# A two-layer graph network on one core: the last block's output rows are rectified in step six and turned in steps nine and ten, the last bias addition changes engine, and two loads of the second layer are issued behind its first gathers

**Profiler page.** The page is one execution under the profiler, slowest core; times in us unless marked ns, Lnnn a source line. Parts: engine busy times, 40 slices in busy tenths (PEclk is TensorE's granted clock), DMA queues, the critical chain, the costliest instruction groups (busy, mean ns, idle before and its releaser), DMA issues.

```text
span 1976.6 us, 26582 instructions
## 1 busy us (share of the span) xinstructions
PE 1895.0 (96%) x8276; PEld 1540.9 (78%) x8276; DVE 1474.5 (75%) x2931; ACT 790.6 (40%) x1348; POOL 340.1 (17%) x305
## 2 busy tenths in 40 slices
PE   7899999999999999999999999999999998699999
PEld 5677877878778787787877878778787787588887
DVE  6786786777777768777686776867868675687886
ACT  4434343353433434434434344343433444233232
POOL 1102021120210202202012021120211202422220
PEclk9999999999999999999999999999999998899999
DMA  5302132121321213212232122221222215678883
GB/s 178 115 25 72 50 113 72 45 71 50 113 72 46 72 51 113 71 46 70 65 99 72 47 73 69 92 71 49 76 75 73 71 26 161 203 268 293 290 276 139
DMA packets 130659, 199.36 MB, mean 101 GB/s; under 512 B 8859, under 2 KB 49835, under 8 KB 130256
## 3 DMA queue, kind: packets, MB, share of 16 engines
q1 hardware_dynamic: 120870, 177.45, 26.7%
q0 software_dynamic: 9600, 20.51, 3.5%
q10 hardware_dynamic: 42, 0.02, 0.0%
HBM read 125.45 MB, written 83.46 MB: 106 GB/s over the span
## 4 chain that ended last, share of the span: by engine, by line
PE 58%; DVE 19%; ACT 11%; issue 11%; DVEq 0%; DMA 0%; ACTq 0%; SPq 0%; POOL 0%; POOLq 0%
PE out_bank L283 13%; PE out_bank L284 13%; PE out_bank L285 13%; DVE ht L897 5%; PE hid_bank L283 5%; PE hid_bank L285 5%; PE hid_bank L284 5%; DVE sum_bank L922 3%; ACT h L277 2%; DVE nodes_stat L234 2%; ACT hid_bank L741 2%; ACT hid_hi L745 2%; ACT hn L277 2%; PE sum_bank L1213 2%; DVE hid_lo L935 2%
## 5 line engine op out<-in xcount | busy, mean ns | idle before, releaser
L283 PE MATMUL out_bank<-w_hi,hid_hi 128*128 128x512 f32 x936 | 370.1, 395 | 10.0 <-DVE hid_lo L935 6.5
L283 PE MATMUL hid_bank<-g_hi,w_hi 128*128 128x512 f32 (+1 forms) x960 | 370.2, 386 | 1.6 <-DVE g_lo L927 0.9
L935 DVE TENSOR_TENSOR hid_lo<-hid_bank,hid_hi 128x512 fp32r<-128x512 f32 x236 | 162.0, 687 | 279.2 <-ACT hid_hi L745 237.7
L284 PE MATMUL hid_bank<-g_lo,w_hi 128*128 128x512 f32 (+1 forms) x960 | 370.1, 386 | 0.0
L285 PE MATMUL hid_bank<-g_hi,w_lo 128*128 128x512 f32 (+1 forms) x960 | 369.6, 385 | 0.0
L284 PE MATMUL out_bank<-w_lo,hid_hi 128*128 128x512 f32 x936 | 365.3, 390 | 0.0
L285 PE MATMUL out_bank<-w_hi,hid_lo 128*128 128x512 f32 x936 | 365.2, 390 | 0.0
L741 ACT ACTIVATE hid_bank<-hid_bank,b_col 128x512 f32<-128x512 f32 x240 | 156.5, 652 | 204.7 <-PE hid_bank L285 204.5
L735 ACT ACTIVATE g_hi<-sum_bank 128x512 fp32r<-128x512 f32 x240 | 141.1, 599 | 206.7 <-DVE sum_bank L922 206.6
L283 PEld LDWEIGHTS out_bank<-w_hi,hid_hi 128*128 128x128 f32 x936 | 176.1, 188 | 60.3 <-DVE hid_lo L935 20.5
L897 DVE STREAM_TRANSPOSE ht<-h 32x512 f32<-32x512 f32 x304 | 213.5, 702 | 4.5
(11 more groups left out here) (199 smaller groups left out, 2565.3 us busy)
## 6 DMA issues: line engine op xcount, KB each, us to landing
turned<-turned SPq DMA_DIRECT2D x20, 1024.0 KB, 8.8
h<-in_x SPq DMA_DIRECT2D x19, 1024.0 KB, 5.2
res<-in_x SPq DMA_DIRECT2D x19, 1024.0 KB, 5.3
normed<-hn SPq DMA_DIRECT2D x19, 1024.0 KB, 4.3
mid<-res SPq DMA_DIRECT2D x19, 1024.0 KB, 4.3
turned<-turned SPq DMA_DIRECT2D x76, 256.0 KB, 4.0
res<-mid SPq DMA_DIRECT2D x19, 1024.0 KB, 6.3
out<-res SPq DMA_DIRECT2D x19, 1024.0 KB, 6.2
```

The source lines that it names most:

```text
L283: pe.matmul(bank, s_hi, m_hi, start=start, stop=False)
L284: pe.matmul(bank, s_hi, m_lo, start=False, stop=False)
L935: dve.tensor_tensor(lo, hid_bank[s % 2][:, 0:BN], hi.bitcast(F32), ALU.subtract)\
```

**Old kernel.**

| | before |
|---|---|
| time, median of 3 runs (range) | 1978.33 us (1977.07 to 1979.38) |
| the profiled execution's own time | 1978.15 us |
| its span | 1976.6 us |
| TensorE busy | 1895.0 us (96%) |
| VectorE busy | 1474.5 us (75%) |
| ScalarE busy | 790.6 us (40%) |
| GpSimd busy | 340.1 us (17%) |
| TensorE busy in 800 to 880, 880 to 960 and 960 to 1040 us | 78.26, 78.25 and 78.29 us of 80 |
| TensorE busy in 1650 to 1690 us, and granted clock | 32.58 us of 40, 0.96 |
| TensorE busy in 1690 to 1740 us, and granted clock | 38.65 us of 50, 0.83 |

**Reference program.**

```python
h = maximum(layernorm(x), 0)                     # x: 10000 x 512, fp32
out = h @ W_self + b_self
for r in range(3):                               # 2500 edges, three relations
    agg = segment_sum(h[src] * (edge_type == r), dst)
    out += maximum((h + agg) @ W1[r] + b1[r], 0) @ W2[r] + b2[r]
x = x + out
h = maximum(layernorm(x), 0)                     # second layer
deg = 1 + number of incoming edges; dinv = 1 / sqrt(deg)
agg = segment_sum over edges and self loops of (h @ W_gcn)[src] * dinv[src] * dinv[dst]
x = x + (agg + b_gcn) @ W_dense + b_dense
```

**Patch.** ScalarE's rectification of the last block's rows stood in two parts behind the first sums of relation one and ahead of step three; now it stands in one piece between steps six and seven. VectorE's four transposes stood ahead of step six and behind step nine; now two stand ahead of step ten and two behind it. In the last block they move behind step seven. GpSimd's `finish` and `residual` stand together behind the gather numbered 3b+3. The last block's addition of `bias2` goes from GpSimd to VectorE, between the low parts of the fused matrix. SyncE waits for the gather of tile R-1 before it issues the loads `load_turned1(1, 1)` and `load1(1, 1)`.

```diff
--- before.py
+++ after.py
@@ -463,6 +463,7 @@
                     body(NB - 2 * TURN + i, NB // TURN - 2 + i // TURN, i % TURN, 2 * TURN - i)
 
             res_in, stored, finished = sem("res_in"), sem("stored"), sem("finished")
+            last_biased = sem("last_biased")
             normed_out, turned_made, turned_out = sem("normed_out"), sem("turned_made"), sem("turned_out")
             indexed, gathers = sem("indexed"), sem("gathers")
             t_done, t_copied = sem("t_done"), sem("t_copied")
@@ -555,9 +556,10 @@
                     for j, k in enumerate(TAIL):
                         sp.wait_ge(outs.ready, J * NB + j + 1)
                         sp.dma_start(tail_rows(normed, j), h[0:k, j, :]).then_inc(normed_out, 16)
+                    sp.wait_ge(rows1[R - 1].gathered, 16)
                     load_turned1(1, 1)
                     load1(1, 1)
-                    sp.wait_ge(finished, NB)
+                    sp.wait_ge(last_biased, len(TAIL))
                     for j, k in enumerate(TAIL):
                         sp.dma_start(tail_rows(mid, j), res[0:k, j, :]).then_inc(stored, 16)
                     store_turned(NB - 1, turned_last)
@@ -625,7 +627,7 @@
                                 pool.wait_ge(slots_stored, 16 * (k + 1))
                                 pool.sem_inc(tables_free, 1)
 
-                    def gather(w, first=False, residual_of=None):
+                    def gather(w, first=False, between=None):
 
                         pool.wait_ge(rows.ready, w + 1)
                         pool.wait_ge(more.done, KC * (rounds * w) + 1)
@@ -638,8 +640,8 @@
                                                 bounds_check=last_row, oob_is_err=False).then_inc(rows.gathered, 16)
                         if first:
                             store_rounds()
-                        if residual_of is not None:
-                            residual(residual_of)
+                        if between:
+                            between()
                         more.on_gpsimd(pool, rounds, w, (g_ready, KC * (w + 1)), last_row)
 
                     def residual(b):
@@ -651,7 +653,7 @@
 
                     def finish(b):
 
-                        pool.wait_ge(outs.ready, J * (b + 2) if b is not NB - 1 else J * NB + len(TAIL))
+                        pool.wait_ge(outs.ready, J * (b + 2))
                         pool.wait_ge(biases_copied, 2)
                         pool.tensor_tensor(res[:, :, :], res[:, :, :],
                                            bias2[:, :].unsqueeze(1).to_broadcast([P, J, D]), ALU.add).then_inc(finished, 1)
@@ -659,12 +661,16 @@
                     gather(0, True)
                     gather(1)
                     gather(2)
-                    gather(3, residual_of=0)
+                    gather(3, between=lambda: residual(0))
                     gather(4)
+
+                    def exchange(b):
+                        finish(b - 1)
+                        residual(b)
+
                     with pool.Fori(1, NB - 1) as b:
                         gather(R * b + 2)
-                        finish(b - 1)
-                        gather(R * b + 3, residual_of=b)
+                        gather(R * b + 3, between=lambda: exchange(b))
                         gather(R * b + 4)
                     gather(R * NB - 1)
                     finish(NB - 2)
@@ -700,7 +706,6 @@
                     pool.wait_ge(normed_out, 16 * (NB + len(TAIL)))
                     gather1(0, 0)
                     gather1(1, 1)
-                    finish(NB - 1)
                     for r in range(R):
                         more1.on_gpsimd(pool, rounds, r, (u_ready, KC), last_row)
                     turns(pool, body1)
@@ -750,16 +755,10 @@
                             act.wait_ge(tables_done, 1)
                             high_part(act, 3)
                         summed(R * b + 1, 1, 0, (self_done, b + 1))
-                        if not head:
-                            act.wait_ge(normed_out, 16 * b)
-                            act.wait_ge(turned_made, J * b)
-                            outs.relu_on_scalar(act, b - 1, hn, res, (0, 1))
                         hidden(b, 2)
                         summed(R * b + 1, 1, 1, None)
                         more.on_scalar(act, rounds, R * b + 1, sum_bank, g_hi[1])
                         rows.stats_on_scalar(act, R * b + 2)
-                        if not head:
-                            outs.relu_on_scalar(act, b - 1, hn, res, (2, 3))
                         hidden(b, 3)
                         rows.split_on_scalar(act, R * b + 2)
                         if head:
@@ -779,6 +778,10 @@
                         hidden(b, 6)
                         if head:
                             high_part(act, 6)
+                        else:
+                            act.wait_ge(normed_out, 16 * b)
+                            act.wait_ge(turned_made, J * b)
+                            outs.relu_on_scalar(act, b - 1, hn, res)
                         hidden(b, 7)
                         if more_blocks:
                             rows.stats_on_scalar(act, R * (b + 1))
@@ -991,13 +994,13 @@
                             low_part(dve, 5)
                         summed(R * b + 2, 2, 1)
                         more.on_vector(dve, rounds, R * b + 2, sum_bank, g_hi[2], g_lo[2])
-                        if not head:
-                            dve.wait_ge(turned_out, 16 * Q * b)
-                            turn_normed(b - 1, hn, turned, range(2) if more_blocks else range(J))
                         hidden(b, 6)
                         if more_blocks:
                             turn(b + 1, SQUARES[0:7])
                         hidden(b, 7)
+                        if not more_blocks:
+                            dve.wait_ge(turned_out, 16 * Q * b)
+                            turn_normed(b - 1, hn, turned, range(J))
                         if head:
                             one_hot(hot_p, iota_p, P, prt).then_inc(hots_ready, 1)
                         if more_blocks:
@@ -1016,10 +1019,13 @@
                         if more_blocks:
                             transposed(b + 1, 0)
                             if not head:
+                                dve.wait_ge(turned_out, 16 * Q * b)
+                                turn_normed(b - 1, hn, turned, range(2))
+                        hidden(b, 10, not more_blocks)
+                        if more_blocks:
+                            transposed(b + 1, 1)
+                            if not head:
                                 turn_normed(b - 1, hn, turned, range(2, J))
-                        hidden(b, 10, not more_blocks)
-                        if more_blocks:
-                            transposed(b + 1, 1)
                             summed_add(R * (b + 1), 0)
                         hidden(b, 11, not more_blocks)
                         if more_blocks:
@@ -1192,6 +1198,10 @@
                         body(b, True)
                     body(NB - 1, False)
                     for m in range(KC):
+                        if m == 2:
+                            dve.wait_ge(outs.ready, J * NB + len(TAIL))
+                            for j in range(len(TAIL)):
+                                dve.tensor_tensor(res[:, j, :], res[:, j, :], bias2[:, :], ALU.add).then_inc(last_biased, 1)
                         dve.wait_ge(fused_high, m + 1)
                         dve.tensor_tensor(ws_lo[:, m, :], u_bank[m][:, :], ws_hi[:, m, :].bitcast(F32), ALU.subtract)\
                             .then_inc(fused_ready, 1)
```

More of the change, by code:

```diff
@@ L1018, in body @@
                             if not head:
-                                turn_normed(b - 1, hn, turned, range(2, J))
+                                dve.wait_ge(turned_out, 16 * Q * b)
+                                turn_normed(b - 1, hn, turned, range(2))
                         hidden(b, 10, not more_blocks)
@@ L1022, in body @@
                             transposed(b + 1, 1)
+                            if not head:
+                                turn_normed(b - 1, hn, turned, range(2, J))
                             summed_add(R * (b + 1), 0)
```

**After the run.** Change in run time: -0.42%.

| | before | after |
|---|---|---|
| time, median of 5 runs (range) | 1978.33 us (1977.07 to 1979.38) | 1969.87 us (1968.45 to 1971.60) |
| ratio, 95% interval | | 0.9958 (0.9944 to 0.9973) |
| profiled execution: its own time, span | 1978.15, 1976.6 us | 1971.60, 1970.1 us |
| TensorE, VectorE, GpSimd busy | 1895.0, 1474.5, 340.1 us | 1891.3, 1509.7, 343.8 us |
| waits of TensorE recorded from 140 to 1600 us | 30.0 us | 27.9 us |

The kernel became 8.5 us faster; it was forecast 15 us slower. To follow where, one mark a block helps: ScalarE's small square root for a block's output rows (`outs_root`), once a block at the same place in the work. All positions are from the profiled executions, in us; these two differ by 6.5 us, the medians by 8.5.

The account below looks back on a forecast made before the run. The prediction took TensorE, busy for 96% of the span, to bound the kernel. Its sum was 1978 + 18 (looped blocks) - 3 (between the layers) = 1993 us, between 1946 and 2008.

Parts of the forecast that it names:

- That VectorE's stretched split makes TensorE wait, and that this wait vanishes: Looped blocks, before the second half of relation two's sums: VectorE's split takes 2.60 us, not 0.69; the wait vanishes, -25 us.
- What that wait is worth, 1.6 us a block: Looped blocks: 1.6 us a block won, from -25 us for the wait and -4 us for short waits on the split.
- That GpSimd's second addition would fall on VectorE's subtraction of `ht` and `g_hi` and hold it: Looped blocks: addition from about 941.3 to 945.9 us meets the subtraction begun at 941.42, which would end near 947.1.
- What that costs, 2.6 us a block: Steps ten and eleven: low part ready at 949.0, wanted about 948; step eleven's 1.5 us late; 2.6 us lost a block.
- +18: The 18 looped blocks: 2.6 us lost against 1.6 us won, +1.0 us a block, +18 us in all.
- Between the layers, -3 us: Between the layers: bias addition moved -5 us, loads behind the first gathers 1 us gain, late dense weights about +3 us.
- The strongest way to the other side: Looped blocks: the second addition does not hold g_lo<-ht,g_hi, or misses it; only the gain stays, about 1948 us.

**Why the prediction was wrong.**

**The main cause.** The kernel was forecast 15 us slower, at 1993 us, and became 8.5 us faster, 1978.33 to 1969.87 us (ratio 0.9958, 0.9944 to 0.9973), mainly because the 18 looped blocks became 0.37 us shorter each (81.70 to 81.33 us, 6.7 us in all). That small number is the difference of two large ones. Moving the rectification behind step six takes away a wait that cost 2.5 us a block, and makes one that costs 2.1: with the second of GpSimd's two additions cut from 512 to 8 columns, so that it holds nobody, a block takes 79.16 us and the kernel 1930.2 us; with the addition whole and the four transposes moved from steps nine and ten to the block's end it takes 79.2 us and 1936.87 us. In neither does TensorE wait inside these blocks. Against 79.2, 81.70 is 2.5 too long and 81.33 is 2.1; the old wait was not taken away by itself in any run. Between the end of block 18 and the end of the kernel the change gains nothing by the traces: the kernel after leads by 6.9 us, then by 6.5.

**That VectorE's stretched split makes TensorE wait, and that this wait vanishes: right.** The split of the gathered rows fell from 2.60 us to 0.69 us, and the waits of 25.5 and 4.5 us that hung on it went to zero.

**What that wait is worth, 1.6 us a block: wrong; this is the term of the sum that was mis-sized the most.** It is 2.5 us by the block's length. The forecast took it from the recorded waits, and 1.67 us a block is all that the trace records of them, 30.0 us in 18 blocks. But a matmul of this kernel is recorded as busy for 0.39 us while the next one starts 0.23 us behind it. Before the change TensorE's starts at the larger wait were these:

```profile
914.76 0.39 PE L285 MATMUL out_bank<-w_hi,hid_lo 128*128 128x512 f32 x1
916.57 0.72 PE L1213 MATMUL sum_bank<-rows_select,rows_xr 128*128 128x512 f32 x2 [1.42 <-DVE g_lo L927]
917.13 0.40 PE L283 MATMUL hid_bank<-g_hi,w_hi 128*128 128x512 f32 x1
```

From start to start that is 1.81 us where 0.23 would do, and the next pair takes 0.56 us instead of 0.45: 1.7 us lost, not 1.42. The smaller wait, recorded as 0.26, costs 0.5 in the same way. Together 2.2 of the 2.5 us; the rest lies in shorter stops that the list of waits leaves out (the longest with 0.46 and 0.34 us from start to start, at 936.45 us). The forecast measured the gain by recorded idle time and the loss by the times at which results are ready, two different rulers.

**That GpSimd's second addition would fall on VectorE's subtraction of `ht` and `g_hi` and hold it: right.** It was placed 0.1 us ahead of that subtraction and came 0.4 us ahead. The pair of subtractions took 5.37 us instead of 1.29. The Trainium skill's page "SBUF — State Buffer", section "Who interferes with whom", states that a VectorE instruction with two SBUF inputs contends with a GpSimd instruction that reads SBUF, and one with at most one SBUF input, outside its two-port modes, does not; the trace agrees, with 5.37 us for the pair and an unchanged 0.69 us for the low part `hid_lo<-hid_bank,hid_hi`, whose first operand is in PSUM and which ran wholly beside the first addition.

**What that costs, 2.6 us a block: somewhat too much.** It is 2.1 us by the block's length and 2.2 from start to start (0.90 and 1.54 us where 0.23 would do, and 0.11 each time for the first matmul behind the wait). The low part that VectorE subtracts for step ten made TensorE start 0.67 us late where about 1 had been forecast, step eleven's 1.31 us where 1.5 had been, as it came 4.2 us behind step ten's and not 4.5. With 2.5 and 2.1 instead of 1.6 and 2.6 the loop comes out at -7 us instead of +18: both errors point the same way, and together they turned the sign. The new waits need both halves of the move: with the hold and without the transposes in its wake, or with them and without the hold, TensorE doesn't wait.

**Between the layers, -3 us: by the traces +0.4 us, by the medians -1.8 us (8.5 less the loop's 6.7), and made of larger parts than forecast.** The move of the last block's addition of `bias2` from GpSimd to VectorE was put at 5 us and is worth 4.7 us by itself (1978.34 to 1973.6 us). Holding back two loads of 1 MB until the first gathers have landed was put at 1 us and is worth 2.7; the two together, put into the kernel before, gain 7.4 us. The late rectification of the last block was put at 3 us and costs 6.7 on balance: with only that block's rectification and transposes put back where they had been, the kernel takes 1963.19 us instead of 1969.87. The last block itself ran 6.2 us faster after the change (a lead of 6.9 us at its start, 13.1 at its end), which the forecast had no term for: a wait of 3.17 us, with half the rectification ahead of step three, shrank to 1.20, and the granted clock in 1620 to 1650 us was 1.00 instead of 0.89. But the store of `res`, the last load of x and the load of the dense weights follow the rectification in SyncE's order, so the weights were asked for at 1658.54 us, 0.9 us later than before. TensorE waited 11.9 us for them, and its granted clock in 1650 to 1690 us was 0.79 where it had been 0.96. The step that missed here was to count how much later the weights come, and not how much earlier TensorE would ask for them.

**The strongest way to the other side** was named as the hold not happening, for 1948 us. The hold did happen, and the kernel was faster all the same. Without it the kernel takes 1930 us. The way that came true, a held subtraction whose cost is smaller than the old wait, was not among those considered.

**What to carry to other kernels.**

Price a wait of a pipelined engine by the distance between starts on both sides, against the distance in undisturbed work, and use that ruler for what a change takes away and for what it adds; recorded idle time was a quarter to a third too small here. When an operation of GpSimd is moved off one two-operand operation of VectorE, look where it and the ones chained behind it land: the 14.6 us from the first addition to the second could be read from the profile before, and so could the collision. In a loop whose last pass is shorter, check the loads that wait in one issuing order behind the moved work, by when they are wanted and not by how much they slip.

**What the runs showed of the hardware.**

Operations with one tensor operand were lengthened too, and GpSimd's as well as VectorE's. While GpSimd's first addition ran (920.50 to 925.11 us), VectorE's comparison that makes the selection matrix, with one tensor of 512 columns in SBUF, took 0.70 us instead of 0.49, and ended 0.3 us behind the addition. From 300 to 1500 us all 15 comparisons that met this addition took 0.70 us, and the other 30 took 0.49. The seven transposes ahead of it, most of which ran beside the addition, took 4.98 us, 0.70 each, as they do elsewhere. GpSimd's copy of one index a row, 0.18 us elsewhere, took 0.65 us in every block where it came right behind the second addition, as the held subtractions of VectorE began to run. First VectorE, then GpSimd, in the kernel after:

```profile
918.24 4.98 DVE L900 STREAM_TRANSPOSE ht<-h 32x512 f32<-32x512 f32 x7
...
924.69 0.70 DVE L178 TENSOR_SCALAR rows_select<-node_iota,slots_sb 128x512 fp32r<-128x512 f32 x1 [0.16 <-DVE rows_small L177]
```
```profile
939.71 0.65 POOL L636 COPY index<-slots_sb 128x1 int32 x1
```
